# Four more units of an attention loop have their second half transposed by DMA, with the words parted by POOL

### Which function is being tuned?

```python
def _L0_gnn_ref(h, adj, Wq, bq, Wk, bk, Wv, bv, Wo, bo):   # D_MODEL 256, 8 heads of 32
    q = split_heads(h @ Wq.T + bq)
    k = split_heads(h @ Wk.T + bk)
    v = split_heads(h @ Wv.T + bv)
    scores = jnp.einsum('bhqd,bhkd->bhqk', q, k) * scale
    scores = jnp.where((adj == 0)[None, None, :, :], -jnp.inf, scores)
    attn = jax.nn.softmax(scores, axis=-1)
    out = jnp.einsum('bhqk,bhkd->bhqd', attn, v)
    return out.transpose(0, 2, 1, 3).reshape(b, n, D_MODEL) @ Wo.T + bo

def _L1_gnn_ref(x, adj, W, b):
    Wi, Wj = (W[:, :Din], W[:, Din:])
    mi = jnp.einsum('bkd,od->bko', x, Wi)
    mj = jnp.einsum('bkd,od->bko', x, Wj)
    a = adj.astype(x.dtype)
    deg = a.sum(axis=1)
    return deg[None, :, None] * (mi + b) + jnp.einsum('ij,bjo->bio', a, mj)

x = _layernorm(x + _L0_gnn_ref(x, adj, ...))     # x: (8, 1024, 256), adj: (1024, 1024)
x = _layernorm(x + _L1_gnn_ref(x, adj, W, b))
```

### What does the change do?

Units 18, 19, 22 and 23 leave out their second half on PE and DVE too. POOL first copies the ring slot's last 512 probabilities as 16-bit words with low and high words apart (`part`), one DMA transpose turns the two planes, and POOL joins them (`join_parted`); there are no gathers, and the values are read from `v_rows` in their own order. DVE waits for POOL's parting before it writes the slot again. SP's program sends these four ahead of the crossing of unit 24. On POOL the parting of units 18 and 19 comes before the second `guard_cols`, and the parting of 22 and 23 before the addition of `bo` to all rows. The other calls of `part` and `join_parted` do nothing here, as do the calls `join(.., 2)` that are gone: no octet has three crossed pairs. The scratch for the descriptors of POOL's DMAs is set to 4,096 bytes of a partition.

```diff
--- before.py
+++ after.py
@@ -45,6 +45,7 @@
 LAST_GROUPS = tuple((2 * p, 2 * p + 2) for p in range(PAIRS - 1)) + ((NT - 2, NT - 1), (NT - 1, NT))
 
 CROSSED = (24, 28, 32, 36, 40, 44, 48, 52, 56)
+PARTED, PLACE = (18, 22), 2
 SLOTS = 2
 BLOCK = P // 2
 KEYS = HALF // P
@@ -79,7 +80,12 @@
 
 def is_crossed(t):
 
-    return t - t % 2 in CROSSED
+    return t - t % 2 in CROSSED + PARTED
+
+
+def is_parted(t):
+
+    return t - t % 2 in PARTED
 
 
 def halves_on_pe(t):
@@ -172,6 +178,7 @@
         table_loader = sb("table_loader", [P, 1])
         warm_up = sb("warm_up", [P, P], BF16)
         k_parts1 = sb("k_parts1", [P, 2, N], F32R)
+        parted_words, parted_turned = (sb(n, [P, 2, 2, KEYS, P], U16) for n in ("parted_words", "parted_turned"))
         wqk_sb = sb("wqk_sb", [P, G, 2, DC, P])
         wv_sb, wo_sb = (sb(f"w{n}_sb", [P, DC, D]) for n in "vo")
         bqk_sb = sb("bqk_sb", [P, G, 2])
@@ -283,6 +290,7 @@
         qk_made, hi_made, lo_made, v_made, v_kept = sem("qk_made"), sem("hi_made"), sem("lo_made"), sem("v_made"), sem("v_kept")
         q_made, q_hi_made, q_lo_made = sem("q_made"), sem("q_hi_made"), sem("q_lo_made")
         crossed, gathered = [sem(f"crossed{r}") for r in range(RING)], [sem(f"gathered{s}") for s in range(SLOTS)]
+        parted, parted_crossed, parted_joined = sem("parted"), [sem(f"parted_crossed{i}") for i in range(2)], sem("parted_joined")
         joined, v_moved = sem("joined"), sem("v_moved")
         scored, lowered, probs_made = sem("scored"), sem("lowered"), sem("probs_made")
         turned_made = [sem(f"turned_made{b}") for b in range(BANKS)]
@@ -299,7 +307,11 @@
 
         def crossings(t):
 
-            return sum(is_crossed(n) and n % RING == t % RING for n in range(t + 1))
+            return sum(is_crossed(n) and not is_parted(n) and n % RING == t % RING for n in range(t + 1))
+
+        def partings(t):
+
+            return 2 * PARTED.index(t - t % 2) + t % 2 + 1
 
         def free_of(use):
 
@@ -407,12 +419,20 @@
                 for odd in range(2):
                     sp.dma_start(v_late[part * BLOCK:(part + 1) * BLOCK, odd::2, :, :],
                                  v_rows[odd * BLOCK:(odd + 1) * BLOCK, KEYS + 2 * part:KEYS + 2 * part + 2, :, :]).then_inc(v_moved, 16)
-            for t in CROSSED:
-                cross(t)
-                if t - 2 in CROSSED:
-                    gather_words(t - 2)
-                cross(t + 1)
-                if t + 2 not in CROSSED:
+            def cross_parted(t):
+
+                sp.wait_ge(parted, partings(t))
+                if partings(t) > 2:
+                    sp.wait_ge(parted_joined, partings(t) - 2)
+                sp.dma_start_transpose(parted_turned[:, t % 2, :, :, :].rearrange("p w k n -> p (w k) n"), parted_words[:, t % 2, :, :, :].rearrange("p w k n -> p (w k n)")).then_inc(parted_crossed[t % 2], 16)
+
+            for t in sorted(CROSSED + PARTED):
+                if t in PARTED:
+                    cross_parted(t)
+                    cross_parted(t + 1)
+                else:
+                    cross(t)
+                    cross(t + 1)
                     gather_words(t)
 
             for first, end in LAST_GROUPS:
@@ -500,39 +520,62 @@
                     pool.tensor_copy(turned_place(t + u, 1).bitcast(U16).rearrange("p k (n w) -> p k n w", w=2),
                                      words[:, slot_of(t), :, :, u, :].rearrange("p w k n -> p k n w")).then_inc(joined, 1)
 
+            def part(pair):
+
+                for t in (pair, pair + 1) if pair in PARTED else ():
+                    pool.wait_ge(probs_made, t + 1)
+                    if partings(t) > 2:
+                        pool.wait_ge(parted_crossed[t % 2], (partings(t) - 1) // 2 * 16)
+                    pool.tensor_copy(parted_words[:, t % 2, :, :, :], ring[:, t % RING, HALF:N].bitcast(U16).rearrange("p (k n w) -> p w k n", k=KEYS, w=2)).then_inc(parted, 1)
+
+            def join_parted(pair):
+
+                for t in (pair, pair + 1) if pair in PARTED else ():
+                    pool.wait_ge(parted_crossed[t % 2], (partings(t) + 1) // 2 * 16)
+                    pool.wait_ge(pv_made, t - OCT + 1)
+                    pool.tensor_copy(turned_place(t, 1).bitcast(U16).rearrange("p k (n w) -> p k n w", w=2),
+                                     parted_turned[:, t % 2, :, :, :].rearrange("p w k n -> p k n w")).then_inc(parted_joined, 1)
+
             def load_edges(tiles):
 
                 for t in tiles:
                     pool.dma_start(edges[t], adjT[t * P:(t + 1) * P, :]).then_inc(edges_in[t], 16)
 
-            for o in range(2):
-                find_edges(o)
-                guard_cols(o)
+            find_edges(0)
+            guard_cols(0)
+            find_edges(1)
+            part(18)
+            guard_cols(1)
+            join_parted(18)
+            part(22)
             pool.wait_ge(late_in, 3 * 16)
             pool.wait_ge(x_in, 16)
             pool.tensor_tensor(rows[:, :, :], rows[:, :, :], bo_sb[:, :].unsqueeze(1).broadcast_to([P, NT, D]), ALU.add).then_inc(x_biased, 1)
-            join(2, 0)
+            join_parted(22)
             find_edges(2)
             for p in range(PAIRS - 1):
                 odd, even = 2 * p + 3, 2 * p + 4
+                part(OCT * odd + PLACE)
                 guard_cols(2 * p + 2)
                 scale_bias(p)
                 join(odd, 0)
                 if odd == OCTETS - 1:
                     load_edges(range(1, 4))
+                join_parted(OCT * odd + PLACE)
                 find_edges(odd)
                 deviation(p)
                 join(odd, 1)
-                join(odd, 2)
+                if even < OCTETS:
+                    part(OCT * even + PLACE)
                 if odd == OCTETS - 1:
                     load_edges(range(4, NT))
                 guard_cols(odd)
                 bias_x1(p)
                 if even < OCTETS:
                     join(even, 0)
+                    join_parted(OCT * even + PLACE)
                     find_edges(even)
                     join(even, 1)
-                    join(even, 2)
                 if even == OCTETS - 2:
                     pool.wait_ge(scored, UNITS - OCT)
                     load_edges(range(1))
@@ -760,7 +803,9 @@
                     dve.wait_ge(scored, e + 1)
                     if e % (2 * OCT) < 2:
                         dve.wait_ge(mask_made, query_tile(e) + 1)
-                    if e >= RING and is_crossed(e - RING):
+                    if e >= RING and is_parted(e - RING):
+                        dve.wait_ge(parted, partings(e - RING))
+                    elif e >= RING and is_crossed(e - RING):
                         dve.wait_ge(crossed[e % RING], crossings(e - RING) * 16)
                     nc.vector.tensor_tensor_reduce(ring[:, e % RING, :], scores[:, e % 2, :], mask[:, query_tile(e), :], -SCALE, 3e38,
                                                    ALU.add, ALU.min, low[:, e:e + 1]).then_inc(lowered, 1)
@@ -993,13 +1038,17 @@
                         pe.wait_ge(attn_made, o)
                     if o == 0:
                         pe.wait_ge(v_kept, len(V_STEPS))
-                if first == NT // 2 and crossed_pairs(o):
+                if first == NT // 2:
                     if o == CROSSED[0] // OCT:
                         pe.wait_ge(v_moved, 4 * 16)
-                    pe.wait_ge(joined, 2 * pair_of(crossed_pairs(o)[-1]) + 2)
+                    if crossed_pairs(o):
+                        pe.wait_ge(joined, 2 * pair_of(crossed_pairs(o)[-1]) + 2)
+                    for t in PARTED:
+                        if t // OCT == o:
+                            pe.wait_ge(parted_joined, partings(t + 1))
                 for k in range(first, first + PV_BATCH):
                     for h in range(HG):
-                        v = v_late[:, k - KEYS, :, :] if k >= KEYS and is_crossed(OCT * o + 2 * h) else v_rows[:, k, :, :]
+                        v = v_late[:, k - KEYS, :, :] if k >= KEYS and OCT * o + 2 * h in CROSSED else v_rows[:, k, :, :]
                         mm = nc.tensor.matmul(pv[h * DH:(h + 1) * DH, 0:2 * P], v[:, o % 2, h * DH:(h + 1) * DH],
                                               turned_of(o, h, k), start=(k == 0), stop=(k == NT - 1))
                     mm.then_inc(pv_made, 1)
@@ -1137,7 +1186,7 @@
         "wijT": by_partition(w1.reshape(D, 2, D).transpose(2, 1, 0).reshape(D, 2 * D)), "bias": laid(L1_gnn_b),
     }
     cores = [{"x": by_partition(x[c]), "xT": laid(x[c].T.reshape(DC, P, N // 256, 256).transpose(1, 2, 0, 3)), **shared} for c in range(CORES)]
-    nc = bacc.Bacc("TRN2", target_bir_lowering=False, num_devices=1)
+    nc = bacc.Bacc("TRN2", target_bir_lowering=False, num_devices=1, dynamic_dma_scratch_size=4096)
     args = [nc.dram_tensor(n + "_dram", a.shape, mybir.dt.from_np(a.dtype), kind="ExternalInput").ap() for n, a in cores[0].items()]
```

### What does the profiler show before the change?

The page is one execution under the profiler, slowest core; times in us unless marked ns, Lnnn a source line. Parts: engine busy times, 40 slices in busy tenths (PEclk is TensorE's granted clock), DMA queues, the critical chain, the costliest instruction groups (busy, mean ns, idle before and its releaser), DMA issues. The chain is left out here.

```text
span 198.8 us, 4105 instructions; the slowest of 8 cores (197.8 to 198.8 us)
## 1 busy us (share of the span) xinstructions
PE 186.5 (94%) x1480; PEld 139.3 (70%) x1480; DVE 140.4 (71%) x287; ACT 143.1 (72%) x266; POOL 81.2 (41%) x129
## 2 busy tenths in 40 slices
PE   8869999999999999999999999999999999999970
PEld 8646887866676775757677676667767775899970
DVE  0144976798998899598986759999576831352673
ACT  2343789898998999979998597999859791012452
POOL 1264583669300190065453404564432499330000
PEclk9999999999999999999999999999999999999996
DMA  5999799899899805376474277456465409940022
GB/s 99 191 203 259 173 209 203 197 256 255 130 283 222 248 6 100 110 111 140 101 167 125 53 83 166 126 108 164 76 132 147 117 7 273 310 156 2 3 106 106
DMA packets 31683, 29.43 MB, mean 148 GB/s; under 512 B 21840, under 2 KB 23824, under 8 KB 31536
## 3 DMA queue, kind: packets, MB, share of 16 engines
q1 hardware_dynamic: 26832, 18.10, 38.8%
q0 software_dynamic: 3968, 10.16, 22.7%
q10 hardware_dynamic: 864, 0.92, 1.8%
HBM read 12.52 MB, written 1.05 MB: 68 GB/s over the span
## 5 line engine op out<-in xcount | busy, mean ns | idle before, releaser
L765 DVE CUSTOM_DVE_ANT_0 ring<-scores,mask 128x1024 f32<-128x1024 f32 x64 | 76.9, 1211 | 2.9 <-PE scores L1028 2.7
L636 ACT ACTIVATE ring<-ring,low 128x1024 f32<-128x1024 f32 x64 | 73.4, 1147 | 6.4 <-DVE low L765 6.1
L1015 PE MATMUL bank<-ident,ring 128*128 128x128 f32 x440 | 67.6, 278 | 2.2 <-ACT probsT L621 1.5
L1015 PEld LDWEIGHTS bank<-ident,ring 128*128 128x128 f32 x440 | 50.8, 140 | 23.4 <-issue 12.4
L1028 PE MATMUL scores<-k_stack,q_stack 128*128 128x512 f32 x128 | 55.7, 466 | 0.4 <-DVE low L765 0.4
L621 ACT ACTIVATE probsT<-bank 128x512 f32<-128x512 f32 x64 | 37.7, 590 | 7.3 <-PE bank L1015 6.0
L1003 PE MATMUL pv<-probsT,v_rows 128*32 128x256 f32 x440 | 34.0, 385 | 0.1
L789 DVE COPY probsT<-bank 128x512 f32<-128x512 f32 x38 | 26.1, 687 | 7.2 <-PE bank L1015 6.9
L500 POOL COPY probsT<-k_parts 128x1024 uint16<-128x1024 uint16 x18 | 20.3, 1153 | 10.7 <-DMA k_parts<-xT_sb 10.7
L1028 PEld LDWEIGHTS scores<-k_stack,q_stack 128*128 128x128 f32 x128 | 22.7, 190 | 1.7 <-DVE low L765 1.3
L465 POOL TENSOR_TENSOR guard<-sums,recip 128x8 f32<-128x8 f32 x8 | 1.7, 209 | 50.9 <-DVE recip L798 50.9
(11 more groups left out here) (101 smaller groups left out, 233.2 us busy)
## 6 DMA issues: line engine op xcount, KB each, us to landing
k_parts<-xT_sb SPq DMA_DIRECT2D x36, 128.0 KB, 2.9
q_stack<-adjT_dram POOLq DMA_DIRECT2D x4, 512.0 KB, 6.2
k_stack<-adjT_dram POOLq DMA_DIRECT2D x4, 512.0 KB, 10.3
mask<-adj_dram POOLq DMA_DIRECT2D x6, 256.0 KB, 8.2
k_stack<-k_parts SPq DMA_DIRECT2D x8, 128.0 KB, 4.6
k_stack<-k_parts POOLq DMA_DIRECT2D x8, 128.0 KB, 4.3
rows<-x_dram SPq DMA_DIRECT2D x1, 1024.0 KB, 12.4
xT_sb<-xT_dram SPq DMA_DIRECT2D x3, 256.0 KB, 6.1
```

The lines of the kernel that those rows point to most:

```text
L636: act.activation(ring[:, e % RING, :], ring[:, e % RING, :], ACT.Exp, bias=low[:, e:e + 1], scale=-1.0, accum_out=sums[:, e // OCT % 2, e ...
L765: nc.vector.tensor_tensor_reduce(ring[:, e % RING, :], scores[:, e % 2, :], mask[:, query_tile(e), :], -SCALE, 3e38, ALU.add, ALU.min, low ...
L1015: mm = nc.tensor.transpose(banks[bank][:, c * P:(c + 1) * P], ring[:, t % RING, k * P:(k + 1) * P], ident[:, :])
```

### How fast was the old version?

| | |
|---|---|
| time of the kernel before, median of 3 runs | 201.89 us (201.51 to 202.1) |
| the profiled execution | 200.62 us, span of the slowest core 198.8 us (cores 197.8 to 198.8) |
| granted PE clock, mean of a core | 0.99 to 1.00 |
| busy in the span: PE, DVE, ACT, POOL | 186.5, 140.4, 143.1, 81.2 us |
| scale and mask, DVE L765 | 64 x 1,211 ns |
| exponential, ACT L636 | 64 x 1,147 ns |
| copy of a first half, ACT L621 | 64 x 590 ns |
| copy of a second half, DVE L789 | 38 x 687 ns |
| join of a unit's words, POOL L500 | 18 x 1,153 ns |
| DMA transpose of a unit, SP L395 | 18, each 3.1 us from issue to landing (median), the first issued at 75.17 us |
| copies of the values to `v_late`, SP L408 | 4, issued 59.5 to 61.8 us, 8.6 us to landing (median) |

### Faster or slower?

Slower: a run takes 1.3% more time than it did.

The changed kernel took 204.47 us (median of 4 runs, 203.8 to 205.77) against 202.0 us of the kernel before in the same comparison: ratio 1.013, 95% interval 1.0073 to 1.0188. It is slower by 2.5 us. In some executions one die or both show a lower clock and a longer time, so each ratio compares only executions without that. The profiled execution took 203.8 us; the slowest of its cores is core 5, with a span of 201.9 us, and the eight spans, which lay within 1.0 us of each other before (197.8 to 198.8), now run from 196.7 to 201.9 us. So core 3 gained 1.8 us in span (198.5 before) while core 5 lost 3.3 us (198.6 before).

The account below looks back on a forecast made before the run. No single engine was far ahead around the change, and ACT, full behind it, limited what PE's 1.4 us and DVE's 2.8 us savings passed on: 201.89 - 0.75 = 201.1 us, range 199.9 to 202.5.

Parts of the forecast that it names:

- a turn and a copy of four units: Units 18, 19, 22 and 23: PE loses 4 x 0.35 = 1.4 us of turns, DVE 4 x 0.69 = 2.8 us of copies.
- ACT then limits: Around units 21 to 24: ACT keeps its exponential and copy per unit, had only 0.64 us idle, and stays full behind.
- about 0.75 us comes through: Of the savings on PE and DVE, only ACT's gain is passed on to the kernel's time, taken as 0.75 us.
- what is added fits beside the path: POOL's eight copies of about 1.15 us, SP's transposes and the moved bias addition stay off the path if they fit.
- the landing of unit 18's words at about 71 us: Unit 18 is parted on POOL at about 65.4 us and its transposed words come back at about 71.
- the parting of 22 and 23 by about 76 us: POOL parts these units just ahead of DVE's reuse of their ring slots at 76.44 and 77.58 us.
- the sending of unit 24 at about 77.4 us: SP's crossing moves from 75.17 us and lands near 80.6; some 1.5 us of DVE's wait is absorbed before ACT reads.
- its way to the other side: Transposes queue behind value copies; unit 24 a further 2 us late; about 1.5 us lost, time about 202.7 us.
- its own deadline (83.45 us): POOL's bias addition (4.6 us) ends near 81 us, before DVE needs it at 83.45 us.

### Why was the prediction wrong?

The prediction was 201.1 us, faster by 0.75 us; the kernel took 204.47 us against 202.0 us.

**The gain was there.** The prediction held that PE and DVE drop a turn and a copy of four units, that ACT then limits, and that about 0.75 us comes through. DVE's units 18 to 22 took 6.61 us on every core instead of 8.01 us; two of the four copies, 0.69 us each, had fallen out by then. With the four copies of the values to `v_late` (the values with their key rows in another order) moved behind the first two transposes, units 18 to 29 took 22.36 us instead of 23.37 us, 1.0 us less, and the kernel ran at 0.9956 (0.9900 to 1.0012) of the time before. In the stretch the mechanism holds and the gain is a little above 0.75 us; in the kernel's time it isn't clear of the noise.

**The step that failed is the claim that what is added fits beside the path.** It put the landing of unit 18's words at about 71 us, and from it the parting of 22 and 23 by about 76 us and the sending of unit 24 at about 77.4 us. On core 5, which runs 0.1 us from the core that the prediction read, the landings came at 72.1 and 74.4 us, POOL began to part unit 22 at 75.58 us and was done with 23 at 77.6 us, and unit 24 was sent at 79.97 us. The 2.6 us between 77.4 and 79.97 us add up from three terms: the first landing was 1.1 us later; POOL stood 1.2 us for the second, which came 2.3 us behind the first and to which the prediction gave no time of its own; and from the end of the parting SP took 2.4 us to send unit 24, behind unit 23, where 1.4 us were allowed. POOL's four copies in between took 4.3 us, 0.7 us less than the 5 us allowed.

**The main cause of the slowdown** is that chain. SP issues the four copies of the values first, at 58.8 to 64.5 us on core 5. The transposes of units 18 and 19 behind them on the same queue landed 6.8 and 7.5 us after issue, where those of units 22 and 23 took 3.1 and 3.4 us. On all eight cores the transpose of unit 18 landed 0.89 to 0.96 us after the last of the four copies, whenever that was. POOL's program joins 18 and 19 before it parts 22 and 23, so DVE stood 2.32 us for its ring slot, and SP's program sends 22 and 23 before 24, so that transpose was sent 4.8 us later than before (79.97 against 75.17 us). On six of the eight cores DVE's start of unit 28, which needs the ring slot of unit 24, followed 0.13 us behind the landing of that transpose. With only the four copies issued behind the first two transposes, these landed after 3.6 and 3.1 us (core 0), the waits for parted words were gone, and the time fell from 1.013 to 0.9956 of the kernel before, 3.5 us. The other link was shown too: with units 18 and 19 alone parted, the two transposes landed as late (5.6 to 7.9 us on seven cores) and the kernel was at 0.9977 (0.9936 to 1.0018), for nothing of the critical path stood behind them.

The prediction had this as its way to the other side: unit 24's transpose a further 2 us late, at a net loss of 0.8 us. It came 2.6 us later than forecast, so that lateness was sized nearly right, and the range was left by what it costs: on core 5 units 18 to 29 took 26.66 us instead of 23.38 us, a net loss of 3.3 us in the stretch, and the kernel lost 2.5 us. Some 1.2 us of the 3.3 us belong to the mask operation told below.

The Trainium skill, "DMA: Bandwidth & Descriptors", section "Queues, rings and completion order", says that SP's DMAs go to one ring on each DMA engine, whose descriptors are consumed in ring order, though a later one may finish its write before an earlier one. The trace agrees as far as it goes: no transpose of unit 18 landed before the last copy ahead of it, and the same transpose, issued at the same 65.3 us (on another core), lands 3.2 us earlier when the copies aren't ahead of it. Whether it waited for the queue's order or for the engines' time isn't shown.

**A cost that the prediction did not see at all** is DVE's mask operation: 5.58 us on core 5 in place of 0.42 us. It wants what POOL holds. In the changed kernel POOL adds the bias from 77.57 to 82.18 us and joins until 84.36 us, and the mask, begun at 79.06 us, ends at 84.64 us. The prediction checked that addition only against its own deadline (83.45 us) and not against what DVE does meanwhile. It looks like the main cause and isn't: with the addition cut to 8 of 2,048 elements the mask took 0.42 us on six cores, DVE stood 1.8 to 4.1 us for the transpose of unit 24 instead, and the time stayed at 1.0130 (1.0082 to 1.0178) of the kernel before. In the kernel before, where that transpose is on time, holding the addition back until it covers the mask made units 22 to 29 longer by 1.26 us on every core and the kernel 1.0104 (1.0042 to 1.0166) of its time. So the collision is real. In the changed kernel it is hidden on six cores, whose masks of 2.5 and 3.4 us end 0.6 to 1.0 us before DVE can go on; on cores 5 and 7 the mask ends last, and without it unit 28 could have started 1.2 and 1.5 us earlier (estimates, from the 0.13 us of the other cores). Core 5 is the slowest of the profiled execution, but only by 0.2 us: core 4, where the mask is hidden, has a span of 201.7 us. So the mask adds to the slowest cores and does not make the slowdown.

The Trainium skill, "SBUF — State Buffer", section "Who interferes with whom", says that `tensor_scalar` in a two-port mode and a GpSimd instruction exclude each other for a whole instruction, and that whoever issues first wins. By that rule the trace agrees on the five cores where the mask lasts 3.40 us: on core 0 it ends at 82.94 us, just behind the addition (78.05 us plus 4.60 us). On cores 5 and 7 it lasted 5.58 and 5.63 us, past the addition and both joins behind it, so the measured wait can be longer than the one instruction in the way. And the same mask operation took 0.42 us at 126.29 us on core 5, within two other instructions of POOL (125.93 to 127.87 us), so there the trace shows no exclusion.

**Open.** The lateness differs from core to core, and it follows the landing of the last value copy: counted from DVE's start of unit 18, that came after 8.9 us on core 3, which waited for no parted words and took 22.67 us for units 18 to 29, and after 10.5 us on core 5, which took 26.66 us. What makes the copies land earlier on one core was not looked into. Nor was the order of POOL or of SP changed by itself; sending unit 24 ahead of 22 and 23 is the test that is missing. DVE's two waits are not priced apart by a run. The rows speak for the later one, for the transpose of unit 24, as it is the one that ends last on six cores.

### What carries over to other kernels?

When a transfer is added to a queue, read the landing times of what is in flight when it is issued, not the median of the same transfer in a quiet stretch, and follow its lateness through every program order behind it: here an engine that joins before it parts and a queue that sends in one order carried the delay to a unit that had nothing to do with it: unit 24's transpose was sent at 79.97 us, and at 75.27 us with the four copies behind. When an operation of POOL is moved, look at what DVE runs beside it in its new place as well as at its deadline. A long instruction next to a loss is not yet its cause; take it away, see whether another wait takes its place, and read on every core which of the two ends last: here it was the transfer on six cores and the long instruction on two.

### What did the runs show of the hardware?

DVE's `tensor_scalar` on bf16, 0.42 us alone, lasted 1.3 to 5.6 us when it began during POOL's addition of the bias (4.6 us, float32), while DVE's operation on the scores (1.2 us) kept its length beside POOL. Beside another instruction of POOL it kept its 0.42 us: on core 5 of the changed kernel at 126.29 us, within two products of the bias with the degrees (125.93 to 127.87 us).

A DMA transpose behind four copies on SP's queue landed 0.89 to 1.07 us after the last of them on 22 of 24 cores (the changed kernel, the one without the bias addition and the one with a single pair parted) and 2.3 and 2.4 us after it on the other two.

Four copies of 128 KB from SBUF to SBUF took 7.3 to 10.3 us to land when issued from 58.8 us on, behind a load of 512 KB issued at 58.09 us, and 2.4 to 3.8 us when issued from 68.2 us on.

The clock can fall in such waits. On core 3 of the kernel without the bias addition, where DVE stood 4.36 and 3.59 us, the windows show the granted clock of PE (the column behind POOL):

```profile
68.00:76.00 8.00, 7.46 (x70) 5.02 (x69) 5.09 (x9) 7.93 (x16) 1.48 (x2) 1.00 1.10 110
76.00:84.00 8.00, 5.18 (x30) 2.84 (x29) 2.71 (x5) 5.17 (x11) 5.16 (x6) 0.65 0.67 116
84.00:92.00 8.00, 7.82 (x56) 5.67 (x58) 7.19 (x14) 4.55 (x7) 2.50 (x6) 0.92 0.54 132
```

In the middle window PE was busy for 5.18 of 8.00 us and its clock averaged 0.65, so it stood for part of it at the lower of its two levels (1.2 of 2.4 GHz); in the first, with 7.46 us busy, it had been at the full 2.4 GHz. Unit 29 followed unit 28 by 3.40 us on this core, where it took 2.68 to 2.69 us on cores 0, 1, 5 and 7 of the same execution. On core 5 of the changed kernel the clock stayed at 1.00 through its own waits.
